# The FFN as seven half-size products on pairs of tiles, with GpSimd sums and an accumulating DMA

**Trace summary.** One profiled execution on the slowest core, in us unless ns is written; L12 is line 12 of the kernel. 1 busy time (PEld: TensorE's weight loads), 2 busy tenths in 40 slices (PEclk: granted clock), 3 DMA queues, 4 the chain that ended last, 5 costly groups with the idle time before them and its releaser, 6 DMA issues.

```text
span 1380.9 us, 31237 instructions; the slowest of 8 cores (1372.0 to 1380.9 us)
## 1 busy us (share of the span) xinstructions
PE 1325.2 (96%) x10457; PEld 783.6 (57%) x10457; DVE 874.4 (63%) x1647; ACT 651.2 (47%) x1101; POOL 178.5 (13%) x349
## 2 busy tenths in 40 slices
PE   3899999999999999999999999997999999999996
PEld 2674766756756757757657667553444444444443
DVE  4877456555655646645655644335778777877787
ACT  4765656656556655656656565671121212121212
POOL 1111212212212112112022112230000000000000
PEclk9999999999999999999999999998999999999999
DMA  8850255456435535614324302688334354435322
GB/s 277 267 141 24 40 100 95 102 85 98 109 74 103 110 72 109 116 42 95 80 60 83 84 15 48 165 275 209 93 106 108 92 154 105 108 92 153 92 61 92
DMA packets 139138, 149.51 MB, mean 108 GB/s; under 512 B 105060, under 2 KB 114408, under 8 KB 130920
## 3 DMA queue, kind: packets, MB, share of 16 engines
q1 hardware_dynamic: 128600, 101.89, 27.2%
q0 software_dynamic: 10384, 45.62, 17.7%
HBM read 133.88 MB, written 37.75 MB: 124 GB/s over the span
## 4 chain that ended last, share of the span: by engine, by line
PE 86%; DVE 4%; DMA 4%; issue 2%; DVEq 2%; ACT 1%; POOL 0%; SPq 0%; ACTq 0%; POOLq 0%
PE fb L417 26%; PE fb L407 11%; PE sc L570 11%; PE zb L495 8%; PE sc L475 8%; PE zb L558 7%; PE fb L558 7%; PE zb L570 4%; DMA r<-x 3%; DMA ws<-zs 1%; PE fb L357 1%; PE sc L368 1%; DVEq L616 1%; DVE st L584 1%; DVE ws L871 1%
## 5 line engine op out<-in xcount | busy, mean ns | idle before, releaser
L973 ACT ACTIVATE ws<-sc,mneg 128x512 bf16<-128x512 f32 (+3 forms) x640 | 395.6, 624 | 307.2 <-PE sc L475 301.6
L417 PE MATMUL fb<-r,ws 128*128 128x512 bf16 x1680 | 427.5, 380 | 3.1 <-DVE ws L651 1.5
L417 PEld LDWEIGHTS fb<-r,ws 128*128 128x128 bf16 x1680 | 161.5, 98 | 150.0 <-issue 13.3
L495 PE MATMUL zb<-ws 128*128 128x129 bf16 x2176 | 228.0, 220 | 1.8 <-POOL ws L1113 1.7
L475 PE MATMUL sc<-ws 128*128 128x512 bf16 (+3 forms) x640 | 221.8, 348 | 2.1 <-ACT ws L973 2.1
L495 PEld LDWEIGHTS zb<-ws 128*128 128x128 bf16 x2176 | 164.9, 98 | 95.3 <-issue 4.5
L407 PE MATMUL fb<-ws,r 128*128 128x128 bf16 x3136 | 207.2, 219 | 0.0
L407 PEld LDWEIGHTS fb<-ws,r 128*128 128x128 bf16 x3136 | 190.9, 98 | 20.5
L1113 POOL TENSOR_TENSOR ws<-ws,tri_sb 128x128 bf16<-128x128 bf16 x256 | 125.6, 495 | 587.5 <-ACT ws L973 585.1
L915 ACT ACTIVATE rstd<-mv,small_sb 128x1 f32<-128x1 f32 x64 | 18.9, 296 | 318.6 <-DVE mv L876 115.2
L570 PE MATMUL sc<-r 128*128 128x512 fp8e4 x720 | 160.3, 379 | 0.0
(11 more groups left out here) (115 smaller groups left out, 1213.0 us busy)
## 6 DMA issues: line engine op xcount, KB each, us to landing
r<-x SPq DMA_DIRECT2D x24, 1024.0 KB, 7.6
r<-fwt SPq DMA_DIRECT2D x64, 256.0 KB, 6.1
out<-ws SPq DMA_DIRECT2D x15, 1024.0 KB, 4.8
zs<-ws SPq DMA_DIRECT2D x64, 128.0 KB, 4.1
wob<-wo POOLq DMA_DIRECT2D x16, 512.0 KB, 12.6
ws<-x SPq DMA_DIRECT2D x8, 1024.0 KB, 7.4
ws<-wq POOLq DMA_DIRECT2D x15, 512.0 KB, 7.3
ws<-wk POOLq DMA_DIRECT2D x15, 512.0 KB, 10.3
```

The lines of the kernel that those rows point to most:

```text
L417: ins = e.matmul(bank[:], w[:, a * 1024 + c * 128:a * 1024 + (c + 1) * 128], b[:, c, t * 512:(t + 1) * 512], start=(first and c == 0), sto ...
L495: ins = e.matmul(zb[u % 3][:, (r % 2) * VW:(r % 2) * VW + 129], P[n % NPT][:, r * 128:(r + 1) * 128], V2[(h // 2) % 2][:, j, h % 2, 0:129] ...
L973: e.activation(P[n % NPT][:, c0:512], bank_s[n][:, c0:512], AF.Exp, bias=mneg[h % 2][:, 0:1], scale=C_ATTN).then_inc(t_exp, 1)
```

**Old kernel.**

- time, median of 3: 1383.61 us (1382.02 to 1607.6)
- the profiled execution: 1382.52 us, span 1380.9 us
- granted TensorE clock of the 8 cores: 0.989 to 0.993
- spans of the 8 cores: 1372.0 to 1380.9 us

**Reference program.**

```python
def _layernorm(x, axis=-1, eps=1e-5):
    m = jnp.mean(x, axis=axis, keepdims=True)
    v = jnp.var(x, axis=axis, keepdims=True)
    return (x - m) / jnp.sqrt(v + eps)

# attn: 16 heads of 128, causal, q, k, v with biases, scores / sqrt(128), softmax
x = x + _layernorm(attn(_layernorm(x)) @ W_O + b_O)          # x is (8, 2048, 2048) f32

alpha = mean(abs(weight), axis=1, keepdims=True)             # weight is (2048, 2048)
bw = where(weight >= 0, 1.0, -1.0) * alpha
x = x + _layernorm(_layernorm(x) @ bw.T + bias)
```

**Modification.** In stage C the FFN is done for pairs of tiles. A pair's 256 x 2048 by 2048 x 2048 product is cut into 2 x 2 blocks (the two tiles, the two halves of the features in and out), and each of 16 column groups g (two per pair) is made of seven products of 8 matmuls in place of eight. Four of them need sums of blocks of ln3, made per pair by GpSimd (`pair_sums`), and sums of sign blocks, made in stage B by VectorE (`sign_quad`) and kept as seven fp8 blocks. Three products per group are copied out by ScalarE (`snapshot`), three results are finished by VectorE from PSUM and a copy (`result`), one is copied by ScalarE; the multiplication by alpha and the bias are done by GpSimd in SBUF. x2 isn't kept for the end: a plain DMA writes it to the output, ScalarE scales and shifts the FFN result in one pass (`finish`), and an accumulating DMA issued by GpSimd adds it to the output in HBM. The last tile goes the old way. The order becomes P1, P2, P3, F0, then two Ps and one F; P has a ring of 4 banks and F one of its own with 4. The two tiles of a pair are transposed after the F before it has ended.

```diff
...
-SEQ_C = [("P", 1)]
-for _i in range(2, 16):
-    SEQ_C += [("P", _i), ("F", _i - 2)]
-SEQ_C += [("F", 14), ("F", 15)]
+    first = 8 * q + (0, 3, 6)[r]
+    return list(zip(SIGN_AT, range(first, first + (2 if r == 2 else 3))))
+
+
+SEQ_C = [("P", 1), ("P", 2), ("P", 3), ("F", 0)]
+for _j in range(1, 7):
+    SEQ_C += [("P", 2 * _j + 2), ("P", 2 * _j + 3), ("F", _j)]
+SEQ_C += [("F", 7)]
+RESULTS = {3: (0, 1), 4: (1, 1), 5: (0, 0), 6: (1, 0)}
...
+    st6 = [nc.alloc_sbuf_tensor(f"st6_{i}", [128, 24], F32) for i in range(4)]
+    mv2 = [nc.alloc_sbuf_tensor(f"mv2_{i}", [128, 2], F32) for i in range(4)]
+    rstd = [nc.alloc_sbuf_tensor(f"rstd_{i}", [128, 1], F32) for i in range(4)]
     nmr = [nc.alloc_sbuf_tensor(f"nmr_{i}", [128, 1], F32) for i in range(3)]
     warm = nc.alloc_sbuf_tensor("warm", [128, 2], F32)
-    corr = nc.alloc_sbuf_tensor("corr", [128, 6], F32)
+    corr = nc.alloc_sbuf_tensor("corr", [128, 8], F32)
     red = nc.alloc_sbuf_tensor("red", [128, 2], F32)
     gat = nc.alloc_sbuf_tensor("gat", [128, 8], F32)
     mxb = nc.alloc_sbuf_tensor("mxb", [128, 2], F32)
     lgb = nc.alloc_sbuf_tensor("lgb", [128, 4], F32)
     mneg = [nc.alloc_sbuf_tensor(f"mneg_{i}", [128, 1], F32) for i in range(2)]
...
+    def place_f(g, m):
+
+        tile, half = {0: (0, 0), 1: (1, 1), 2: (0, 1)}[m] if m < 3 else RESULTS[m]
+        return tile, half * 1024 + g % 2 * 512
+
+    def outs(g):
+
+        return s2_last if g >= NT - 2 else s2
+
+    def operands(j):
+
+        a, s = pairT[j == NPAIR - 1], pairS[j == NPAIR - 1]
+        return [a[:, i * 1024:(i + 1) * 1024] for i in range(4)] + [s[:, i * 1024:(i + 1) * 1024] for i in range(3)]
...
+        def ffn(g, m):
+            j = g // 2
+            a, b, block, ready = ((0, F11, 0, 0), (4, G1, 4, 1), (5, G2, 5, 2), (6, F22, 3, 4), (2, G3, 1, 3),
+                                  (1, F21, 2, 0), (3, G4, 6, 0))[m]
+            if m < 2:
+                sem_b, v = before_f[(g, m)]
+                e.wait_ge(sem_b, v)
+            if g % 2 == 0 and m == 0:
+                e.wait_ge(s_lt[0], 16 * (j + 1))
+                e.wait_ge(s_lt[1], 16 * (j + 1))
+            if g == 0:
+                e.wait_ge(s_bw[block], 16)
+            if ready:
+                e.wait_ge(f_s, 4 * j + ready)
+            if m in (2, 3, 4):
+                e.wait_ge(f_as, 4 * g + m - 1)
+            if m in (5, 6):
+                e.wait_ge(f_dv, 3 * g + m - 4)
+            n = g % 2 * 512
+            for c in range(8):
+                ins = e.matmul(bank_f[g % 2][m % 2][:], operands(j)[a][:, c * 128:(c + 1) * 128], b[:, c, n:n + 512],
+                               start=(m in (0, 1, 5) and c == 0), stop=(m in (5, 6) and c == 7), skip_group_check=True)
+            ins.then_inc(f_mm, 1)
 
         for kind, i in SEQ_C:
-            for s in range(4):
-                if kind == "P":
+            if kind == "P":
+                for s in range(4):
                     proj(i, s)
-                else:
-                    ffn(i, s)
+            else:
+                for g in (2 * i, 2 * i + 1):
...
+        def sign_quad(q, part):
+
+            c = q % 8
+            b11, b12, b21, b22, t1, t2, t4 = sgn
+            lower, upper = fwst[:, 0:512], fwst[:, 512:1024]
+            e.drain()
+            if part == 0:
+                e.wait_ge(s_fw, 32 * (q + 1))
+                if q > 0:
+                    e.wait_ge(s_sw, 16 * q)
+                e.tensor_scalar(sgn4, fwst, 0.0, 0.5, ALU.is_ge, ALU.subtract, saturate=False)
                 e.drain()
-                e.tensor_tensor(aacc, aacc, w, ALU.add).then_inc(f_abs, 1)
+                e.tensor_tensor(t1, b12, b11, ALU.subtract, saturate=False)
+                e.drain()
+                e.tensor_tensor(b12, b22, b12, ALU.subtract, saturate=False).then_inc(f_sgn, 1)
+            if part == 1:
+                e.tensor_tensor(t2, b22, t1, ALU.subtract, saturate=False)
+                e.scalar_tensor_tensor(upper, upper, -1.0, upper, ALU.mult, ALU.max)
+                e.drain()
+                e.tensor_tensor(t4, b21, t2, ALU.subtract, saturate=False).then_inc(f_sgn, 1)
+            if part == 2:
+                if c == 0:
+                    if q > 0:
+                        e.wait_ge(s_al, 2 * q)
+                    e.scalar_tensor_tensor(aacc, lower, -1.0, lower, ALU.mult, ALU.max)
+                else:
+                    e.scalar_tensor_tensor(lower, lower, -1.0, lower, ALU.mult, ALU.max)
+                    e.drain()
+                    e.tensor_tensor(aacc, aacc, lower, ALU.add)
+                e.drain()
+                e.tensor_tensor(aacc, aacc, upper, ALU.add).then_inc(f_abs, 1)
 
...
+        def result(g, m):
+            tile, c0 = place_f(g, m)
+            v = outs(g)[tile][:, c0:c0 + 512]
+            bank = bank_f[g % 2][m % 2]
+            e.wait_ge(f_mm, 7 * g + m + 1)
+            late = g == NT - 1 and m in (5, 6)
+            if m < 6:
+                e.wait_ge(f_as, 4 * g + (3, 2, 1)[m - 3])
+                e.tensor_tensor(v, bank[:], v, ALU.add).then_inc(f_dv, 1)
+            if late:
+                if m == 5:
+                    e.drain()
+                e.tensor_tensor(v, v if m == 5 else bank[:], albc[:, c0:c0 + 512], ALU.mult)
                 e.drain()
-                e.bn_aggr(mv2[2][:], st6[2][:]).then_inc(o_ag4, 1)
-
...
+        def result_stats(g, m):
+            tile, c0 = place_f(g, m)
+            if g < NT - 1 or m < 5:
+                e.wait_ge(f_gb, 4 * g + m - 2)
+            q = c0 // 512
+            e.bn_stats(st6[2 + tile][:, 6 * q:6 * q + 6], outs(g)[tile][:, c0:c0 + 512])
+
+        def aggregate(j, tile):
+            e.drain()
+            if j > 0:
+                e.wait_ge(o_r4, 2 * j)
+            e.bn_aggr(mv2[2 + tile][:], st6[2 + tile][:]).then_inc(o_ag4, 1)
+
...
+        for kind, i in SEQ_C:
+            if kind == "P":
+                for s in range(4):
+                    front_evac(i, s)
+                front_x2(i)
+                if i % 2 == 0 or i == 1:
+                    front_shift(i)
+                continue
+            g = 2 * i
+            result(g, 3)
+            if i < NPAIR - 1:
+                front_shift(2 * i + 3)
+            result(g, 4)
+            result_stats(g, 3)
+            result(g, 5)
+            result_stats(g, 4)
+            result(g + 1, 3)
+            result_stats(g, 5)
+            result_stats(g, 6)
+            result(g + 1, 4)
+            result_stats(g + 1, 3)
+            result(g + 1, 5)
+            result_stats(g + 1, 4)
+            if i < NPAIR - 1:
+                result_stats(g + 1, 5)
+                aggregate(i, 0)
+                result_stats(g + 1, 6)
+                aggregate(i, 1)
...
+        def snapshot(g, m):
+            tile, c0 = place_f(g, m)
+            e.wait_ge(f_mm, 7 * g + m + 1)
+            if g % 2 == 0 and 0 < g < NT - 2 and m < 2:
+                e.wait_ge(s_out[tile], 8 * g)
+            e.copy(outs(g)[tile][:, c0:c0 + 512], bank_f[g % 2][m % 2][:]).then_inc(f_as, 1)
+
+        def scales(j):
+            for tile in range(2):
+                e.wait_ge(o_ag4, 2 * j + tile + 1)
+                if j > 0:
+                    e.wait_ge(o_cor2, 2 * j - 1 + tile)
+                rstd_of(2 + tile).then_inc(o_r4, 1)
+
+        def finish(i):
             e.wait_ge(o_cor2, i + 1)
-            if i == NT - 1:
+            tile = i % 2
+            v = outs(i)[tile]
+            e.activation(v, v, AF.Identity, bias=corr[:, 4 + 2 * tile:5 + 2 * tile],
+                         scale=rstd[2 + tile][:, 0:1]).then_inc(o_x3, 1)
+
+        e.wait_ge(w_mm, 7 * WGROUPS)
+        front_scale(0)
+        front_norm(0)
+        for kind, i in SEQ_C:
+            if kind == "P":
+                front_scale(i)
+                if i % 2 == 0 or i == 1:
+                    front_norm(i)
+                continue
+            for g in (2 * i, 2 * i + 1):
+                for m in (0, 1, 2):
...
+                    finish(2 * i - 1)
+                if g < NT - 1:
+                    snapshot(g, 6)
+            if i < NPAIR - 2:
+                scales(i)
+                finish(2 * i)
+                finish(2 * i + 1)
+            if i == NPAIR - 1:
+                scales(i)
+                finish(2 * i)
+                e.wait_ge(o_cor2, NT)
                 for s in range(4):
                     cols = slice(s * 512, (s + 1) * 512)
-                    e.wait_ge(o_add, 4 * i + s + 1)
-                    e.activation(s2[i % 2][:, cols], s2[i % 2][:, cols], AF.Identity, bias=corr[:, 4:5],
+                    e.wait_ge(o_add, s + 1)
+                    e.activation(s2_last[1][:, cols], s2_last[1][:, cols], AF.Identity, bias=corr[:, 6:7],
                                  scale=1.0).then_inc(o_x3, 1)
-            else:
-                e.wait_ge(o_add, 4 * i + 4)
```

(149 more changed lines are left out.)

247 lines of the change are left out of this document (88 added, 159 removed).

**Predicted.** TensorE was taken to bound stage C, busy in every slice: 1383.6 us less 27.6 us of matmuls plus 10 us taken back gave 1366 us, 8 times in 10 between 1357 and 1382 us.

**Outcome.** Run time went up by 6.1%.

The changed kernel takes 1470.8 us (median of 4, 1459.24 to 1474.7), the kernel before 1385.09 us beside it (median of 4; one of the four took 1607.6 us, a slower state of the chip that comes with any kernel here and that the ratio leaves out): ratio 1.0612, 95% interval 1.0585 to 1.064. The profiled execution took 1471.51 us and spans 1470.0 us on its slowest core, core 3, which is also the slowest core of the kernel before (1380.9 us).

What follows compares the result with a forecast made beforehand.

Steps and rivals of the forecast that it cites:

- The FFN's matmuls: Stage C: 128 matmuls fewer over 8 pairs, at 0.216 us each, 27.6 us less, all on the path.
- GpSimd was sized: Stage C: about 1.3 us for 512 columns, 2.5 us for 1024; 31 us of GpSimd work in a pair's 51.8 us.
- The 1 us a pair: Stage C: about 1 us lost per pair where VectorE, late, reads a bank that the sixth product waits for.
- The strongest way to a slower kernel: Stage C: GpSimd at 2.0 and 4.0 us, 48 us per pair, kernel 1396 us; slower by over 2% given 0.05.
- stage B for 1 us: Stage B: about 1 us of bank waits for the longer sign work, less or more.
- some 9 us taken back: Stage C: its part of the 10 us taken back from the gain, which also counted about 1 us in stage B.
- The tail: End of the kernel: stays as long, plus little for the accumulating DMA; no size given.
- The first pair: Stage C: 1 us taken back at the first pair of tiles.
- The last pair: Stage C: some 3 us taken back before it; its ln3, transposes and sums must fit into F6's 24 us.

**Why the prediction was wrong.**

**What was right.** The FFN's matmuls fell by 128, at 0.216 us each 27.6 us of work; TensorE's count went from 10457 to 10329. GpSimd was sized rightly: 1.15 us for 512 columns and 2.1 us for 1024 against estimates of 1.3 and 2.5 us, so 27 us of work per pair of tiles in the 51.8 us that TensorE needs for it, and TensorE waited for the sums only at the first and the last pair. The 1 us a pair put down for a readout that the sixth product waits for is right in kind and size: 0.7 to 1.5 us in each of the six middle pairs on core 3. The strongest way to a slower kernel that was named, a slow GpSimd, is not what happened. The Trainium skill, in the GPSIMD Engine Reference, section Engine selection, puts an elementwise operation with two inputs at about twice VectorE's time; here the ratio is 1.154 / 0.692 = 1.7, by the bias addition of 128x512 f32 on either engine. For the sums of 128x1024 bf16 the trace doesn't agree: 2.12 us on GpSimd, and 0.69 us for an addition of that shape on VectorE, 3.1 times.

**The step that failed: stage B for 1 us.** The prediction gave the longer sign work of stage B "about 1 us of bank waits, less or more". It cost 55 us (814.2 to 869.0 us, medians of the cores; 67.5 of the 89.1 us by which core 3, the slowest, is longer). This is the main cause of the measured outcome. Pauses of TensorE took 48.9 us of the stage in place of 7.1, and its matmuls, the same ones, ran for 821.1 us in place of 807.0 (medians over the cores). VectorE's busy share of some 60% said nothing of this: it works in order, and what counts is what stands in its list just ahead of a readout for which TensorE waits. Two things came there, and putting both right gave 40 of the 55 us back.

- The sign weight is loaded into one staging buffer of twice the size in place of two, so a load can be issued only when the piece before is done. The loads themselves landed no later (on core 3 a median of 6.2 us and at most 12.5 after their issue, before 6.1 and 12.2), but VectorE stood 81 us (median of the cores) before its pieces, where it had stood for at most 4.3 us; at one such place TensorE idled 4.8 us and then ran at a granted clock of 0.50. With a second buffer alone the kernel took 1445.8 us, and stage B 854.0 us: 15 us back.
- The last part of the second piece of each head, 2.1 us at step 22, stands ahead of the readout at step 23 and of the squares. In the kernel before nothing of the kind stood between steps 18 and 28. With the second buffer and this piece at steps 17, 18 and 20 in place of 18, 20 and 22, stage B took 829.3 us: 25 us more back, the gaps at that place 21.0 to 0.2 us on core 3. With the four sums per piece left out and nothing else, stage B took 857.5 us, 11.5 us back, and the gaps at that place stayed (19.5 us against 18.5), for the part at step 22 holds none of the sums. So most of what came back came by position and not by less arithmetic; what the earlier piece gives with a single buffer no run shows.
- 15 us of stage B stay open. With both put right, VectorE still waits for the store of the piece before (23.9 us on core 3), which is now written in 256-byte pieces, and on that core 6.6 of 13.2 us of gaps in the heads with sign work stand at the boundary of the heads, ahead of which the third piece stands. Neither was taken away alone.

That step also left out the clock: a gap was counted once. By the medians over the cores, stage B is at half clock for 18.8 us after and for none before, and matmuls ran in 18.1 us of that; half of it, an estimate of 9 us, is lost on top of the gaps.

**Stage C: some 9 us taken back, 48 us in fact.** It was to shrink by 27.6 us less some 9 and grew by 20 (451.5 to 471.6 us). (The terms named, 1 us a pair, 3 us, 1 us and the 1 us of stage B, add up to 11 to 13 us and not to 10, which changes little.) Three terms were too small, and the first was missing.

- The start of the stage, for which the prediction had no term: the longest gap there went from 8.3 to 16.2 us, on one core to 26.2. The sign blocks are 7 MB in place of 4, and they come in beside the x tiles and the transposes of z (the attention's output), whose packets of 256 bytes took up to 247 ns each on core 3, and at most 40 ns at this point of the kernel before. With x loaded first, the gap only moved to the transposes, whose packets took up to 430 ns on core 7, and the kernel took 1475.7 us; with the sign blocks after both, the longest gap was 11.4 us, stage C 458.1 us and the kernel 1453.9 us. The Trainium skill, in DMA: Bandwidth & Descriptors, section Queues, rings and completion order, says that each DMA engine takes turns between its queues packet by packet. The rows agree in part: small packets are slow while the 8 KB packets of the other queue come in, and fast (29 ns) as soon as they have ended; but the 430 ns stand in a stretch of 10 us with 28 large packets beside 527 small ones, for which turns alone don't account.
- The tail, "as long, plus little": from the last matmul to the end 21.8 us after and 11.2 before, 10.6 us. The trace splits it. From that matmul's end up to ScalarE's last operation it took 11.8 us where it took 8.0, as the last group's scaling, bias and statistics stand one after the other on VectorE: 3.8 us. From there to the end it took 9.6 us where it took 2.9: 6.7 us. The last four stores of 256 KB landed in 9.1 us (median) where they took 2.5, beside an accumulating DMA of 1 MB that took 9.6; no run left that DMA out, so its part in the slower stores is not shown.
- The first pair, put at 1 us: TensorE waits for its sums for up to 7.5 us by core (median 4.9; 4.4 and 3.1 us in two waits on core 3, none on two cores), and for some 4 us on most cores also with the sign blocks loaded later.
- The last pair, put at 3 us: TensorE waits about 7 us there (on most cores 3.6, 1.3 to 1.7 and 2.0 us), also where the start of the stage is mended: for the sums and for the readouts behind them.

The clock has a smaller part here than it seems. Stage C is at half clock for 49.7 us in place of 16.6, but matmuls ran in only 15.3 us of that, 4.2 before; the rest falls in pauses and behind the last matmul. Half of the difference, an estimate of 5.6 us, was taken from the 27.6.

With the second buffer, the moved piece and the later blocks together the kernel took 1404.6 us, 1.7% over the kernel before. That is stage B at 829 us and stage C at 458 us: no core comes under the 449 us of stage C before. The matmuls of stage C then run for 411.5 us in place of 431.7, but its pauses take 24.9 us in place of 9.6 and the part behind the last matmul 10.5 us more, so the gain is given back inside the stage even with its start mended.

**What to carry to other kernels.**

When a change in one stage needs other operands, price the stage that makes them by where each new operation stands in an engine's list, not by that engine's busy share: a wait of 9 us for a load in an engine that works in order becomes a wait of everyone behind it. Halving the number of staging buffers is a change in timing even if the bytes stay the same and the loads land as fast as before; look how long before its use a load can be issued, and compare with how long it takes to land when others load too. Before a late transfer is moved ahead in its queue, look at what shares the DMA engines with it; here moving x ahead made the transposes late, and holding back the large blocks helped both.

**What was unexpected in the hardware.**

- A 256 KB weight load took 12.4 us to land at the place shown, where a megabyte of other weights and two loads of 512 KB had been issued by another queue in the 16 us before. Over the whole kernel the median was 6.2 us on core 3, and 6.1 us in the kernel before, whose longest was 12.2 us: the slow loads had always been there, and two buffers hid them.
- Transposes of 512 KB, some 2000 packets of 256 bytes, suffered more from large neighbours than I had thought: 18 to 40 ns a packet in the kernel before, up to 430 ns beside 1 MB loads (core 7, x loaded first), where the loads' own packets of over 2 KB took 305 to 638 ns. The small ones were slowest when few of the large were left.
- A pause of 4.8 us in TensorE was followed by a stretch at a granted clock of 0.50. The gaps of 1.0 and 0.7 us in each head with the second buffer almost never were: on that core, with 12 such pairs, one stretch of 3.4 us at half clock falls in the heads with sign work.
